# Two-layer decoder on eight cores: one set of scale transposes, one group of turned values and one bank moved

### Which function is being tuned?

```python
# layer 0 cross attention: 16 heads of 128, keys and values from ctx (64 x 128 a sequence)
q = rmsnorm((x @ Wq).reshape(B, Sq, 16, 128), gq)
k = rmsnorm((ctx @ Wk).reshape(B, Skv, 16, 128), gk)
v = (ctx @ Wv).reshape(B, Skv, 16, 128)
p = softmax(einsum(q, k) / sqrt(128))
x = layernorm(x + (p @ v).reshape(...) @ Wo)
...
# layer 1 cross attention: 16 query heads, 8 key and value heads
k1 = ctx @ L1_xattn_Wk
v1 = ctx @ L1_xattn_Wv
```

### What does the change do?

The first set of scale transposes, which stood behind the scores of unit 1, is issued between the two heads of the sixth query pair. The second group of turned values, which stood behind the last projection, is issued behind the second weighing, into bank 7, and its copy on ScalarE moves ahead of the copy of the third turned pair. The wait for that copy is repeated ahead of the transposes that write bank 7. The fourth key group of layer 1's cross attention gets bank 4 instead of bank 1, and the first scores there wait for its copy.

```diff
-    late += weighed(0) + turned1(0) + weighed(1) + weighed(2) + weighed(3) + turned1(1) + valued1(0) + turned1(2) + valued1(1)
+    late += weighed(0) + turned1(0) + weighed(1) + turned1(1) + weighed(2) + weighed(3) + valued1(0) + turned1(2) + valued1(1)
...
-    fixed["vt1", 0] = 7
+    fixed["vt1", 0] = fixed["vt1", 1] = 7
+    fixed["k1", 3] = 4
...
-            def queries(name, i, w):
+            def queries(name, i, w, between=None):
 
                 b = step(name, i)
                 for l in range(2):
+                    if l == 1 and between:
+                        between()
...
             for i in range(NP):
-                queries("q0", i, xq_w)
+                queries("q0", i, xq_w, (lambda: query_scales(0)) if i == 5 else None)
...
                 if i == 4:
                     score1(1)
-                    query_scales(0)
...
             turned1(0)
             weigh0(1)
+            turned1(1)
             turn_pairs(U1, 2)
             project0(0)
...
             project0(3)
-            turned1(1)
             values1_pair(0)
             values_out("v1", 1, 0, x1o_w, 0, True)
+            wait_copied(pe, "vt1", 1)
             transposes(2)
...
             def score4(u):
+                if u == 0:
+                    wait_copied(pe, "k1", 3)
...
# ScalarE
             turned1(0)
             weighed(1)
+            turned1(1)
             turned_pairs(U1, 2)
             weighed(2)
             turned_pairs(U1, 3)
             weighed(3)
-            turned1(1)
```

### What does the profiler show before the change?

One profiled execution on the slowest core, in us unless ns is written; L12 is line 12 of the kernel. 1 busy time (PEld: TensorE's weight loads), 2 busy tenths in 40 slices (PEclk: granted clock), 3 DMA queues, 4 the chain that ended last, 5 costly groups with the idle time before them and its releaser, 6 DMA issues.

```text
span 243.0 us, 4343 instructions; the slowest of 8 cores (240.3 to 243.0 us)
## 1 busy us (share of the span) xinstructions
PE 217.4 (89%) x1767; PEld 163.5 (67%) x1767; DVE 134.2 (55%) x296; ACT 115.5 (48%) x220; POOL 53.4 (22%) x58
## 2 busy tenths in 40 slices
PE   2989997699898999999997889999998899988990
PEld 1543656577676887697574556878886788754990
DVE  1398983575778002456499687394325228625345
ACT  2022666222457211756549596626673363543452
POOL 1776299300000000000000000033430060392001
PEclk9999999889999999999999999999999999999998
DMA  6999954999529800000000000820000000000001
GB/s 176 273 338 321 319 233 113 305 324 289 185 80 326 289 3 0 0 3 1 0 3 2 3 0 0 259 104 0 0 0 3 0 0 3 4 0 0 3 0 43
DMA packets 3620, 24.32 MB, mean 100 GB/s; under 512 B 560, under 2 KB 1040, under 8 KB 2320
## 3 DMA queue, kind: packets, MB, share of 16 engines
q1 hardware_dynamic: 3600, 24.04, 31.0%
HBM read 23.77 MB, written 0.26 MB: 99 GB/s over the span
## 4 chain that ended last, share of the span: by engine, by line
PE 56%; ACT 13%; DVE 11%; DMA 8%; POOL 5%; SPq 3%; issue 2%; DVEq 0%; ACTq 0%
DMA HL<-in_f 8%; PE ps L774 7%; PE ps L508 7%; PE ps L594 6%; PE ps L903 4%; PE ps L556 4%; PE ps L980 4%; PE ps L470 4%; SPq L303 3%; PE ps L788 3%; POOL S_r L384 3%; POOL S L389 3%; PE ps L945 2%; PE ps L914 2%; ACT S L1212 2%
## 5 line engine op out<-in xcount | busy, mean ns | idle before, releaser
L395 POOL TENSOR_TENSOR S_r<-S,S_r 128x1024 fp32r<-128x1024 f32 x4 | 9.6, 2393 | 127.9 <-ACT S_r L1290 127.9
L1014 ACT ACTIVATE S<-ps 128x512 f32<-128x512 f32 x36 | 21.1, 594 | 29.8 <-PE ps L444 13.0
L774 PE MATMUL ps<-HL_r,S_r 128*128 128x256 f32 x136 | 18.3, 283 | 1.1 <-ACT HL_r L1177 1.0
L774 PEld LDWEIGHTS ps<-HL_r,S_r 128*128 128x128 f32 x136 | 16.9, 188 | 2.1 <-issue 1.6
L508 PE MATMUL ps<-first,S 128*128 128x256 f32 x64 | 16.8, 412 | 0.7 <-ACT first L1018 0.7
L1344 DVE TENSOR_TENSOR Y<-ps,X 128x512 f32<-128x512 f32 x4 | 2.8, 692 | 24.0 <-PE ps L594 16.0
L470 PE MATMUL ps<-S,VT 128*64 128x256 f32 x128 | 15.8, 387 | 0.0
L556 PEld LDWEIGHTS ps<-S 128*64 128x64 f32 x384 | 12.2, 137 | 3.9 <-issue 3.9
L903 PE MATMUL ps<-OT,S 128*128 128x256 f32 x64 | 14.5, 379 | 0.0
L508 PEld LDWEIGHTS ps<-first,S 128*128 128x128 f32 x64 | 12.4, 202 | 3.1 <-ACT first L1018 0.9
L594 PE MATMUL ps<-S,OT 128*128 128x256 f32 x64 | 14.4, 381 | 0.0
(11 more groups left out here) (226 smaller groups left out, 464.0 us busy)
## 6 DMA issues: line engine op xcount, KB each, us to landing
S<-in_x_q SPq DMA_DIRECT2D x2, 2048.0 KB, 18.1
S<-in_x SPq DMA_DIRECT2D x1, 3072.0 KB, 13.6
S<-in_l_o SPq DMA_DIRECT2D x1, 3072.0 KB, 25.3
S<-in_x_o SPq DMA_DIRECT2D x2, 1024.0 KB, 15.9
S<-in_l_comp SPq DMA_DIRECT2D x1, 2048.0 KB, 13.5
S<-in_f SPq DMA_DIRECT2D x1, 2048.0 KB, 9.3
S<-in_x_k SPq DMA_DIRECT2D x2, 512.0 KB, 8.9
S<-in_x_v SPq DMA_DIRECT2D x1, 1024.0 KB, 12.2
```

The source lines that it names most:

```text
L395: g.tensor_tensor(x1q_lo[:, :, cut], x1q_w[:, :, cut], x1q_hi[:, :, cut].bitcast(F32), ALU.subtract).then_inc(q1_wlo, 1)
L774: last = mm(ps[:, 2 + 2 * s + j % 2, 0:CN], w[s][:, k, j * P:(j + 1) * P], x[:, k, :], start=n == 0 and k == 0, stop=n == len(gu) - 1 and ...
L1014: act_(dst, bank(b), ACT.Copy).then_inc(step_free[b], 1)
```

### How fast was the old version?

| | |
|---|---|
| Time, median of 3 | 245.15 us |
| The profiled execution | 244.75 us, span 243.0 us on its slowest core |
| TensorE matmuls busy | 217.4 us (89%) |
| VectorE, ScalarE, GpSimd busy | 55%, 48%, 22% |
| The chain that ended last | TensorE 56%, ScalarE 13%, VectorE 11%, DMA 8% |
| One pair of query heads, eight matmuls | 1.99 us |
| Granted TensorE clock, mean | 0.989 on that core, 0.983 to 0.996 on all |

### Did it help?

New time over old: 0.9933, so faster.

The changed kernel takes 243.42 us (median of 7 runs). The ratio to the kernel before is 0.9933 with a 95% interval of 0.991 to 0.9956: of 245.15 us that is 1.6 us less (1.1 to 2.2). The profiled execution took 243.6 us, with a span of 241.8 us on its slowest core. The ratio leaves out executions in which one die was granted less clock, which the median holds.

The account below looks back on a forecast made before the run. TensorE, busy 89% of the span, was taken as the bound, so its short idle stretches count: -0.6 (scale transposes), -0.25 net (turned values), -0.4 (key group) give -1.25 us, 245.15 to 243.9 us; range 243.0 to 245.2 with 80%.

Parts of the forecast that it names:

- The scale transposes: First set, ahead of which TensorE waited 0.61 us for ScalarE's row: one head's matmuls cover the wait, -0.6 us.
- The turned values at the third turn: Second group moved into 0.95 us of idle: bank 7 is freed late, so the turn starts near 77.85, +0.4 us.
- The turned values at the norm: End of the projections: with the group gone, ScalarE's logarithm and all behind it come about 0.65 us earlier, not 1.03.
- The key group: Fourth key group: its 0.70 us bank wait goes, but transposes behind it need the normalized rows, so -0.4 us.
- The way to the other side: ScalarE's second turned copy (0.60 us) before the third turned pair, and less clock for denser TensorE, eat the gains: 245.8 us.
- the term of bank 7: Ahead of the third turn: the first group's copy frees the bank at 76.72, moved matmuls start near 76.8, +0.4 us.

### Why was the prediction right?

The prediction gave 243.9 us (243.0 to 245.2), -1.25 us in all, added up from three parts that each use or remove a short idle stretch of TensorE. Measured were 243.42 us and a ratio of 0.9933, about -1.6 us. **The main cause is that TensorE, busy 89% of the span, stands idle less: it no longer waits 0.61 us for the scales, it does four matmuls of the values in what was a wait of 0.95 us, and where it waited 0.70 us for a bank it now waits 0.28 us for the norm's rows. The stages that this touches became shorter by 0.64, 0.40 (0.64 less 0.24) and 0.42 us, together 1.46 us**, on every core, and the 85 us between them and the 47 us behind them kept their length. Each part alone gave the same shortening as in the full change: with only the scale transposes moved the first stage went from 13.49 to 12.86 us, with only the turned values moved the next two from 7.77 and 22.49 to 8.01 and 21.85 us, with only the key group's bank changed the last from 4.74 to 4.32 us. The parts add.

- **The scale transposes, forecast -0.6 us.** They waited 0.61 us for a row that ScalarE made; one head's matmuls, about 1 us, now cover that. Measured -0.64. The prediction allowed that VectorE would get its scales up to 0.1 us later than it could use them. It did not: it began to take them at 60.46, 0.61 us behind the start of the subtraction ahead, and in the kernel before the distance was the same (62.78 and 62.17).

- **The turned values at the third turn, forecast +0.4 us.** They went into a wait of 0.95 us for VectorE, but bank 7 was still being emptied by ScalarE. The turn came 0.29 us later and the projection behind it 0.24. The mechanism was right, the size too large, and this is the largest miss of the sum: I added the 1.03 us of the four matmuls' row, while from their start to the next start is 0.97 us (73.81 to 74.78), and TensorE began 0.05 us after the copy's end, not 0.08. When these matmuls were put into bank 4, the idle time ahead of them was gone and the cost at the projection with it (7.77 us again). The Trainium skill, "Perfetto Trace Analysis", section "Matmuls", says that independent matmul groups should rotate through different PSUM banks so that the emptying of one overlaps the next; this case agrees, with 0.24 us for one reuse too soon, and 0.42 us for the fourth key group.

- **The turned values at the norm, forecast -0.65 us.** Taking 1.03 us of matmuls out ahead of the norm gave 0.64 us. The prediction's step was that ScalarE's logarithm stood queued behind the copy of the first value half, that this copy would move ahead of the norm's statistics, and that the logarithm and all behind it would then come 0.65 us earlier. The traces show this. Counted from VectorE's addition, the copy began at 1.08 us instead of 1.95 (93.28 - 92.20 and 96.87 - 94.92), the logarithm at 1.80 instead of 2.45, the table load at 2.83 instead of 3.47. The copy gained 0.87 us because TensorE came to the value matmuls that much sooner; the logarithm gained 0.65, since it now follows VectorE's statistics, which end at 93.97. The turned values' own copy of 0.60 us, which left this place, had held nothing up: ScalarE stood idle for 0.49 us behind it. What the prediction did not say is that the value copy must be gone from ScalarE's row, and not only stand behind the logarithm. When the logarithm alone was put ahead of that copy in the kernel before, it came 0.59 us earlier behind the addition, but the table load only 0.09 us earlier, and the stage still took 22.52 us. The Trainium skill, "ScalarE: Activation LUTs", section "What ACT_TABLE_LOAD costs", gives about 1283 ns for the load, and the trace agrees with 1.28 us. The Trainium skill adds there about 1380 ns for a drain at every switch; no such time is seen here, where the load begins 0.01 us after the copy before it and the next copy 0.02 us after the load, so the measurement decides.

- **The key group, forecast -0.4 us.** Its wait of 0.70 us for bank 1 is gone, but the transposes now wait 0.28 us for the norm's rows. Measured -0.42. The step was right: the next limit is the norm's rows, not the whole wait. The size was in part luck, because it was not worked out: the distance that the prediction named, from the end of the rows' writing to the transposes, is 0.26 us (188.92 to 189.18), and it took 0.4. The transposes came 0.54 us earlier behind the addition (2.82 us instead of 3.36), more than 0.26, because the kernel lets the first two begin when the first half of the rows is written; 0.12 us of it was lost again up to the first queries (1.50 us instead of 1.38).

- **The way to the other side**, 245.8 us by less clock for a denser TensorE and by ScalarE's extra copy ahead of the third turned pair, did not come. The granted clock was 1.00 between 60 and 100 us on both sides. The copy ran at 74.98, the turned pair behind it at 75.47, and TensorE needed that pair only at 78.76, after a projection of 3.62 us.

The measured gain by time is 1.6 us in its middle, and its interval of 1.1 to 2.2 us holds the 1.46 us of the stages; no stage shows more. Of the 0.21 us between these 1.46 and the forecast of 1.25, 0.16 lie in the term of bank 7.

### What carries over to other kernels?

Where one engine is busy nine tenths of the time, list its waits with what ended each, and for each ask which limit comes next: the gain is the distance to that limit, not the wait. A wait filled with other work pays in full only if that work has a bank that is free when the wait begins (here a bank freed too late cost 0.24 us of 0.64), and taking work out ahead of a norm pays only as far as the whole row of small steps on the other engine moves (0.64 us for 0.97 us of matmuls). Judge such changes by the stages of the trace, which repeated to 0.02 us, when each part is worth less than the time of a run scatters.

### What did the runs show of the hardware that was not expected?

The start of the kernel scatters by 2.9 us, twice what the change saves. The first scores began between 54.24 and 57.12 us on the eight cores of one execution of the changed kernel. Part of this is TensorE's clock. On core 0 of the kernel before, the eight query matmuls behind the first transposes took 3.38 us, on core 2 of the same execution 1.99 us:

```profile
44.88 0.67 PE L433 MATMUL ps<-early,X 128*128 128x128 f32 x4 [1.30 <-DVE X L1360]
46.24 3.38 PE L508 MATMUL ps<-first,S 128*128 128x256 f32 x8 [0.69 <-ACT first L1018]
```

```profile
44.74 0.67 PE L433 MATMUL ps<-early,X 128*128 128x128 f32 x4 [1.72 <-DVE X L1360]
46.09 1.99 PE L508 MATMUL ps<-first,S 128*128 128x256 f32 x8 [0.69 <-ACT first L1018]
```

While they ran, core 0 had a mean granted clock of 0.57 (the third number from the end of the row), near the lower of the clock's two levels, 1.2 of 2.4 GHz; over the stretch from 46 to 60 us it was 0.88:

```profile
46.25:49.40 3.15, 3.15 (x8) 2.41 (x9) 0.00 (x0) 0.00 (x0) 0.00 (x0) 0.57 1.00 296
46.00:60.00 14.00, 13.76 (x96) 10.64 (x96) 7.48 (x19) 2.71 (x5) 0.00 (x0) 0.88 1.01 299
```

Both cores had idle stretches ahead of these matmuls, core 2 even the longer one (1.72 us against 1.30), and of the two only core 0 fell to the lower level for a while. The length of that stretch does not decide it: of the four cores with 1.72 us two fell, of the four with 1.30 us three. The eight matmuls took 1.39 us longer on core 0, and up to the first scores, from 46.24 to 56.67 against 46.09 to 54.84, the loss was 1.68 us, more than the stages that the change shortens give together. In the profiled execution of the kernel before these eight matmuls took 3.05 to 3.56 us on five cores, whose spans were 242.0 to 243.0 us, and 1.99 us on three, with spans of 240.3 to 241.3 us. After the change they took 3.10 to 3.66 us on three cores, with spans of 240.8 to 241.8 us, and 1.99 us on five, with 239.0 to 239.7 us. Like cores against like, the spans are 1.2 us and 1.5 us shorter in the mean (242.4 to 241.2, and 240.8 to 239.3). What decides which cores fall was not tried.
